# Ten weight buffers instead of six, with the combine factors reloaded into them, and four output buffers

### What does this kernel compute?

```python
logits = jnp.einsum('bmd,npd->bmnp', x, phi_n)
D = jax.nn.softmax(logits, axis=1)
C = jax.nn.softmax(logits.reshape(bsz, m, n * p), axis=-1)
Xs = jnp.einsum('bmd,bmnp->bnpd', x, D)
hdn = _layernorm(Xs, ln_g[:, None, :], ln_b[:, None, :])
hdn = jnp.einsum('bnpd,ndh->bnph', hdn, w1) + b1[:, None, :]
hdn = jax.nn.gelu(hdn, approximate=False)
Ys = jnp.einsum('bnph,nhd->bnpd', hdn, w2) + b2[:, None, :]
Y = jnp.einsum('bsd,bms->bmd', Ys.reshape(bsz, n * p, d), C)
```

### What was edited?

`NW` goes from 6 to 10. The load of pair 6 is issued in the last image's turn, behind the last move of image 6 and a wait for the last attention projection; pairs 7, 8 and 9 are issued behind the last moves of image 7 (before, pairs 0 to 5 were issued ahead of that, and pair 6 when TensorE was done with pair 0). From then on the load of pair p + 10 is issued when TensorE is done with pair p, so the last load is issued in the turn of pair 21.

The room comes from the combine factors of images 0 to 5, which have no buffers of their own any more. Images 0 and 1 are reloaded in the turn of pair 16 into the two `LT` buffers, images 2 to 5 in the turns of pairs 22 to 25 into `wbuf[2]` to `wbuf[5]`, whose last weights have been used by then. `NY` goes from 2 to 4: the copy of pair p waits for the move of pair p - 4. Some tensors of the first phase are declared in another order; the first hunk with "..." stands for that.

```diff
--- before.py
+++ after.py
@@ -51,7 +51,7 @@
     EPS = 1e-5
     EPS_NORM = 1e-6
     PAIRS = NX // 2
-    NW = 6
+    NW = 10
     OWN = 4
     CHUNKS = 3
     QUARTERS = 4
@@ -129,29 +129,29 @@
...
@@ -1163,6 +1163,9 @@
             if "a" in parts:
                 pool_rstd(pool, i, mv2, ve2, rs2, mv2_ready, ve2_ready, rs2_ready, xn2_ready)
 
+        def load_combine(sp, i):
+            sp.dma_start(CT_all[i][:, :, :].rearrange("p j t -> p (j t)"), ct_d[i]).then_inc(ct_loaded[i], 16)
+
         def move_xs(sp, i, k):
 
             sp.wait_ge(xs_ready, i * 4 + k + 1)
@@ -1186,7 +1189,7 @@
 
         phase_a.close()
         NT = 4
-        NY = 2
+        NY = 4
         STAT_LEAD = 16
 
         BATCHES = [range(0, 4), range(4, GE)] + [range(j * GE, (j + 1) * GE) for j in range(1, SJ)]
@@ -1206,7 +1209,10 @@
 
         STORED = B - 2
         COMBINED = [0, *range(STORED, B), *range(1, STORED)]
-        CT_all = [sb(f"CT_all{i}", [128, SJ, TOK]) for i in range(STORED)] + [Td(i) for i in range(STORED, B)]
+        CT_SLOTS = 2
+        CT_all = [LT(LAST - 1), LT(LAST)]
+        CT_all += [w[:, 0:SJ * TOK].rearrange("p (j t) -> p j t", j=SJ) for w in wbuf[CT_SLOTS:CT_SLOTS + STORED - 2]]
+        CT_all += [Td(i) for i in range(STORED, B)]
 
         cys = [e[:, :].rearrange("q (i u f) -> q i u f", i=B, u=2)
                for e in [sb("cys0", [128, GX * YW])] + ein[0:QUARTERS - 1]]
@@ -1449,12 +1455,16 @@
                     if i >= 1:
                         for k in range(4):
                             move_xs(sp, i - 1, k)
+                            if i == B - 1 and k == 3:
+
+                                sp.wait_ge(proj_ready, B)
+                                load_w(sp, OWN + 2)
                         if i - 1 < STORED:
                             store_combine(sp, i - 1)
                 for k in range(4):
                     move_xs(sp, B - 1, k)
 
-                for p in range(OWN + 2, NW):
+                for p in range(OWN + 3, NW):
                     load_w(sp, p)
                 for p in range(PAIRS):
                     if p == 2:
@@ -1464,13 +1474,17 @@
                         load_w(sp, p + NW)
                     store_outputs(sp, p)
 
-                    i = p - (PAIRS - STORED)
-                    if i >= 0:
-                        if i == 0:
-                            for u in range(2):
-                                sp.wait_ge(CT_stored[u], STORED // 2 * 16)
-                        sp.dma_start(CT_all[i][:, :, :].rearrange("p j t -> p (j t)"), ct_d[i]
-                                     ).then_inc(ct_loaded[i], 16)
+                    if p == 16:
+                        sp.wait_ge(U_ready, B)
+                        sp.wait_ge(tpart_ready, B)
+                        for u in range(2):
+                            sp.wait_ge(CT_stored[u], STORED // 2 * 16)
+                        load_combine(sp, 0)
+                        load_combine(sp, 1)
+                    if PAIRS - NW <= p < PAIRS - NW + STORED - 2:
+
+                        sp.wait_ge(Y_ready, p + 1)
+                        load_combine(sp, p - (PAIRS - NW) + 2)
                 for n, i in enumerate(COMBINED):
                     sp.wait_ge(out_ready, n + 1)
                     sp.dma_start(out[i].rearrange("(t p) e -> p t e", t=2), h2_all[:, i, :, :]
```

More of the change, by code:

```diff
@@ L131, in vit_tower @@
         wproj = sbp(phase_a, "wproj", [128, GROUPS, EMB])
[L132 to L136, removed]
-        xT = [wbuf[1][:, u * KC * TOK:(u + 1) * KC * TOK].rearrange("p (k t) -> p k t", k=KC) for u in range(2)]
[L138 to L142, removed]
+        xT = [wbuf[1][:, u * KC * TOK:(u + 1) * KC * TOK].rearrange("p (k t) -> p k t", k=KC) for u in range(2)]
         qT = sbp(phase_a, "qT", [128, GROUPS, TOK], F32R)
@@ L154, in vit_tower @@
         PT = sbp(phase_a, "PT", [TT, 3, HEADS, TT])
+        phiT = sbp(phase_a, "phiT", [FC, 2, SJ, 128])
+        rest_sign = sbp(phase_a, "rest_sign", [128, 1])
+        phisum = sbp(phase_a, "phisum", [FC, 2, NPX])
+        phirs = sbp(phase_a, "phirs", [FC, 2, NPX])
+        parity = sbp(phase_a, "parity", [128, 1])
+        hb = sbp(phase_a, "hb", [TT, 2, EMB])
+        st1 = sbp(phase_a, "st1", [TT, 2, 6])
+        mv1 = sbp(phase_a, "mv1", [TT, 2, 2])
+        ve1 = sbp(phase_a, "ve1", [TT, 2])
+        rs1 = sbp(phase_a, "rs1", [TT, 2])
         turned = [sbp(phase_a, f"turned{part}", [128, 2, blocks, 32]) for part, blocks in enumerate(DEN_BLOCKS)]
```

### What did one profiled run look like?

One profiled execution on the slowest core, in us unless ns is written; L12 is line 12 of the kernel. 1 busy time (PEld: TensorE's weight loads), 2 busy tenths in 40 slices (PEclk: granted clock), 3 DMA queues, 4 the chain that ended last, 5 costly groups with the idle time before them and its releaser, 6 DMA issues.

```text
span 484.2 us, 10112 instructions; the slowest of 8 cores (475.6 to 484.2 us)
## 1 busy us (share of the span) xinstructions
PE 459.5 (95%) x3914; PEld 431.8 (89%) x3914; DVE 334.1 (69%) x881; ACT 233.0 (48%) x584; POOL 92.2 (19%) x110
## 2 busy tenths in 40 slices
PE   7799899999999999999998889899999988999997
PEld 7788799989989999899998869799998988999996
DVE  2497988979889798888966678756676567442521
ACT  1247384786758767668594453334333332434000
POOL 1160114105122151141501051401102012000000
PEclk9899999999999999999999999999999999999999
DMA  8710000703505014040187123899999999989011
GB/s 183 201 50 3 1 1 22 258 4 100 181 18 168 1 50 136 2 133 1 40 251 267 36 65 115 286 268 320 284 287 293 289 278 275 282 248 315 29 39 38
DMA packets 20615, 70.43 MB, mean 145 GB/s; under 512 B 2456, under 2 KB 13576, under 8 KB 16376
## 3 DMA queue, kind: packets, MB, share of 16 engines
q1 hardware_dynamic: 19320, 68.57, 47.3%
q10 hardware_dynamic: 1248, 1.22, 1.1%
HBM read 51.08 MB, written 6.08 MB: 118 GB/s over the span
## 4 chain that ended last, share of the span: by engine, by line
PE 75%; DVE 10%; issue 6%; ACT 4%; DMA 2%; POOL 2%; ACTq 0%; DVEq 0%; POOLq 0%
PE ps L1313 12%; PE ps L1281 9%; PE ps L1407 9%; PE ps L752 8%; PE ps L813 7%; PE ps L1294 5%; PE ps L416 4%; PE ps L494 4%; PE ps L530 3%; PE ps L787 2%; DMA xn<-in_tok 2%; PE ps L1263 2%; PE ps L515 2%; PE ps L457 2%; ACT S L571 2%
## 5 line engine op out<-in xcount | busy, mean ns | idle before, releaser
L1325 ACT ACTIVATE hid<-ps,b1T 128x128 f32<-128x128 f32 x192 | 53.0, 375 | 89.5 <-PE ps L1313 47.5
L571 ACT ACTIVATE S<-S,mn 99x99 f32<-99x99 f32 x192 | 61.8, 410 | 8.8 <-DVE mn L667 8.8
L1313 PE MATMUL ps<-wbuf,hid 128*128 128x192 f32 x384 | 65.5, 327 | 0.0
L1313 PEld LDWEIGHTS ps<-wbuf,hid 128*128 128x128 f32 x384 | 61.9, 190 | 0.5 <-issue 0.3
L1281 PE MATMUL ps<-xs,wbuf 128*128 128x128 f32 x384 | 50.1, 280 | 3.8 <-issue 3.8
L1281 PEld LDWEIGHTS ps<-xs,wbuf 128*128 128x128 f32 x384 | 45.8, 191 | 7.0 <-issue 4.9
L1373 DVE COPY ys<-ps 128x384 f32<-128x384 f32 x32 | 17.9, 558 | 48.0 <-DMA ein<-ys 37.5
L1132 POOL TENSOR_TENSOR Td<-LT,tok_bc 128x396 f32<-128x396 f32 x32 | 33.4, 1075 | 89.1 <-ACT tok_bc L833 89.1
L813 PE MATMUL ps<-xn,E 99*128 99x193 f32 x256 | 47.7, 329 | 1.9 <-ACT E L847 1.2
L752 PE MATMUL ps<-xn2T,phiT 96*128 96x198 f32 x256 | 47.0, 334 | 1.3 <-ACT xn2T L538 0.6
L752 PEld LDWEIGHTS ps<-xn2T,phiT 96*128 96x128 f32 x256 | 42.4, 190 | 2.7 <-ACT xn2T L538 2.3
(11 more groups left out here) (123 smaller groups left out, 789.3 us busy)
## 6 DMA issues: line engine op xcount, KB each, us to landing
wbuf<-in_w SPq DMA_DIRECT2D x32, 1152.0 KB, 11.1
ein<-xs SPq DMA_DIRECT2D x32, 192.0 KB, 2.7
combine_scratch<-Td SPq DMA_DIRECT2D x6, 792.0 KB, 4.5
CT_all<-combine_scratch SPq DMA_DIRECT2D x6, 792.0 KB, 7.3
ein<-ys SPq DMA_DIRECT2D x24, 193.0 KB, 9.0
wbuf<-in_xT SPq DMA_DIRECT2D x7, 594.0 KB, 6.8
cys<-ys SPq DMA_DIRECT2D x8, 193.0 KB, 8.2
out<-h_all SPq DMA_DIRECT2D x8, 148.5 KB
```

Of the source, the lines that this page charges most:

```text
L571: p = act.activation(s, s, ACT.Exp, bias=mn[:, t, n:n + 1], scale=-1.0)
L1313: mm = pe.matmul(ps[:, out_bank(p), u * EMB:(u + 1) * EMB], hid[p % 2][:, u, c, :], ew2[p % NW][:, u, c, :], start=(c == 0), stop=(c == HC ...
L1325: g = act.activation(hid[p % 2][:, u, m, :], ps[:, hidden_bank(p, u), m * 128:(m + 1) * 128], ACT.Gelu, bias=b1T[:, m, 2 * p + u:2 * p + u ...
```

### How long did it take before?

| what | value |
|---|---|
| time, median of 3 runs | 485.62 us (484.08 to 486.01) |
| profiled execution, its own time | 485.99 us |
| span of that execution, core 2, the slowest | 484.2 us |
| TensorE busy, core 2, share of the span | 459.5 us, 95% |
| two expert pairs on TensorE with no wait between (chain, core 2, L1294 at 326.22 to L1294 at 335.19 us) | 8.97 us |
| weight load, 1152 KB, issue to landing, median (from 285 us on) | 11.1 us |
| move of `ys`, 193 KB, issue to landing, median | 9.0 us |
| idle time of VectorE before the copy to `ys` (L1373), ended by a move of `ys`, core 2 | 37.5 us in 17 waits |
| TensorE's wait before the combine for the bias (L1391), core 1 | 2.1 us |
| idle chunk ("issue") before 304.55 us, ended by VectorE's copy to `ys`, core 2 | 2.50 us |
| combine on TensorE, core 2 | 438.82 to 480.77 us |

### What happened to the run time?

The edit saved 0.6% of the run time.

| | kernel before | changed kernel |
|---|---|---|
| time, median | 485.44 us (7 executions) | 483.05 us (481.45 to 485.33, 7 executions) |
| ratio, with 95% interval | | 0.994 (0.9915 to 0.9965) |
| the same once more, later | 484.99 us | 483.39 us, ratio 0.9971 (0.9953 to 0.9989) |
| profiled execution, time and slowest span | 485.99 us, 484.2 us (core 2) | 483.05 us, 481.3 us (core 0) |

The changed kernel is faster by 0.3 to 0.6%. A few executions in which the cores of a die ran at a lower clock (up to 554 us, of either kernel) still count in the medians, here and with the experiments, and are left out of the ratios and of everything else.

What follows compares the result with a forecast made beforehand. The prediction saw TensorE's expert stage almost without gaps beside full DMA engines, transfers falling slowly behind. Core 2's span, 484.2 - 3.8 = 480.4 us, plus 1.8 us between execution time and span, gave about 482.0 us, range 478.5 to 486.0.

Steps and rivals of the forecast that it cites:

- the stall that was to go: Core 2's three waits ahead of a pair's first matmuls in the expert stage, 3.8 us together, expected to go.
- Core 1: Its chain ran through the output buffers' moves, its combine waited 2.1 us for the bias; expected end near 478 to 480 us.
- the gaps of core 2: Expert stage: waits of 0.94, 1.43 and 1.42 us ahead of a pair's first matmuls, put down to transfers falling behind.
- VectorE's waits for moves: VectorE's 37.5 us of waits for output moves, said to be mostly off the path and taken by four output buffers.
- Four more buffers let a load be late by four pairs' time, 18 us: Expert-stage weight loads: four more pairs loaded around 265 to 300 us, so a load may be 18 us late before TensorE notices.
- the missing 2 to 3.5 MB: Expert-stage DMA shortfall: 20 to 30 GB/s over some 110 us, said to be less than the 4.7 MB loaded early.
- the way to the other side: Expert stage: deeper queue delays output moves, VectorE then TensorE stall 4 to 6 us, about 488 us; slower by over 0.5%: 0.11.
- Taking the gaps off the slowest core's span, 484.2 - 3.8 = 480.4 us: Core 2's span of 484.2 us loses its three waits, 3.8 us together, and becomes 480.4 us.
- The combine factors come earlier: Reload of the combine's factors: said to come earlier, when the last weights are in; no size given.

### Why was the prediction right or wrong?

The main cause, as far as it was shown: the change widened two limits that stood at nearly the same place in the expert stage (from the token maximum to the first matmul of the combine). VectorE waited for output buffers (37.5 us of idle time on the slowest core), and its turned inputs then reached TensorE late, with gaps of 0.94, 1.43 and 1.42 us. Close behind stood the weight loads. With four output buffers alone the kernel took 485.8 us, as before (485.6 us), and six cores waited up to 3.8 us for weights; the stage took 128.6 us as the mean of the cores. With the early loads and two output buffers it took 492.2 us. With both it took 483.2 us, with a stage of 126.9 us, and 2.5 us less than with four output buffers alone in the same series (483.4 and 485.8 us).

Two things keep this from being the whole account. With the changed kernel's buffers and the old order of transfers the time was 484.2 us, with a standard error of 0.6 us, so the times show 1.0 us for the new order of transfers by itself, and that is not clear of the scatter; only the stage of the traced executions (128.6 and 126.9 us) speaks for it. And against the kernel before the traced stages are only 0.6 us shorter in the mean, and about 0.9 us of the gain lie ahead of the stage, where the cause was not found.

*The time.* 482.0 us was forecast, 483.05 us was measured, and the direction was right, as was the reading that the stage runs with full DMA engines and that only small gaps can be won. That the number came so close is in part luck: the stall that was to go came back on another core, and an earlier start that stands nowhere in the sum made up for it, as told below. Core 1, whose combine waited 2.1 us for the bias, has no such wait any more and ended at 477.0 us (478 to 480 us forecast).

*The step that failed: the gaps of core 2 were read as late transfers of weights.* The gaps of 0.94, 1.43 and 1.42 us stand ahead of the first matmuls of a pair, and the prediction took them for the transfers that fall behind, and so for something that earlier loads cure. The same wait point also covers the turned inputs. The weights had landed 6.1, 5.4 and 6.0 us before TensorE started on them. With the early loads and two output buffers, gaps of 1.02, 1.43 and 1.02 us stand ahead of the same pairs on the slowest core, with weights that had been there for 25 to 30 us; with four output buffers and the old loads no core has one. VectorE is at work for 5.00 of 5 us around each of the last two gaps, after 3.25 and 3.17 us of idleness that a move ended, and TensorE starts behind its third instruction. Where weights really are late, as in the kernel before with four output buffers, the trace names them, and the wait stands at another place: ahead of the halves (L1294), the first matmuls of the odd pairs, whose loads have the least time (14.5 us from issue to need in the one shown).

*VectorE's waits for moves were called mostly off the path.* Most of the 37.5 us are, but not those in the turns with a bias. These made the gaps on core 2. The prediction gave the four output buffers almost no share; with two of them the same early loads cost 6 us.

*Four more buffers let a load be late by four pairs' time, 18 us.* This held for the loads: the longest took 24.9 us on the slowest core, every load of a pair from 6 on landed 9.4 us or more before its first matmul in that execution, and the only wait for weights that a trace names is in kernels with the old lead. But the prediction set the missing 2 to 3.5 MB against the loads' slack alone. The output moves stand in the same queue, they too took up to 23.3 us, and they have four pairs' time, 18 us. So VectorE still waited 18.5 us on core 0 (37.5 us on the slowest core before), and TensorE stalled once, near 400 us, at a cost of 5.0 us: gaps of 0.78 and 2.09 us, 0.5 us of slow restart behind them and 1.6 us at the lower clock. This is the way to the other side that the prediction named, moves that take over four pairs' time and a stall of 4 to 6 us: it came, but on single cores, and the kernel was not slower for it.

*Taking the gaps off the slowest core's span, 484.2 - 3.8 = 480.4 us.* The gaps were 3.8 us long, but each also slowed the matmuls behind it by some 0.2 us, and core 2's stage was 5.0 us over its floor. More than that, the time is that of the slowest of eight cores, and in the changed kernel another core had a stall of the same 5.0 us. The slowest span came to 481.3 us, and what it gained over 484.2 us in this pair of executions was a start 3.0 us earlier. Over all executions the mean core gained 2.5 us, from 480.4 to 477.9 us.

*The combine factors come earlier, which was given no cost.* They very likely have one. Two of the six reloads (1.6 MB) come in turn 16, in the middle of the stage and not when the last weights are in, as the prediction had it. With these two put into turns 26 and 27, seven of eight cores of the traced execution ran the stage at its floor, 125.7 to 125.8 us. That this makes the kernel faster was not shown (482.7 against 483.2 us, within the scatter).

What stays open beside the 0.9 us ahead of the stage and the share of the new layout: why executions of one kernel still differ by 4 us and more. With the two reloads late, the traced execution (480.8 us) has next to no stall, others took up to 485.8 us, and no trace of a long one was there to look at.

### What carries over to other kernels?

A wait without a named releaser, at a point that covers two things, must be settled by what the other engines do in the microseconds before it, before it is put into a sum. Where one queue carries both large loads and small moves, a deeper prefetch of the loads lengthens every move, so the buffers behind the moves have to grow with it: more output buffers alone brought nothing, earlier loads with two output buffers cost 6 us, and the whole change won 2 to 2.4 us. And with eight cores the time is that of the worst, so removing one core's gap is worth only what the next core has left.

### What did the runs show of the hardware?

In the kernel before, three gaps of 0.9 to 1.4 us on core 2, each some ten microseconds or more from the next, left TensorE's granted clock at 1.00. In the changed kernel two gaps of 0.78 and 2.09 us, 3 us from the start of one to the start of the other, came before a granted clock of 0.60 and 0.54 in the two stretches of 2 us behind them, at a cost of about 1.6 us. In a second execution of the same kernel one gap of 2.09 us by itself left core 1 at 1.00, and core 6, with a gap of 0.3 us some 2 us ahead of its 2.09 us, fell to 0.71, 0.50 and 0.93. The Trainium skill gives 1.2 GHz for the idle and 2.4 GHz for the busy array in "TensorE: Matmul & The Clock Gate", section "Part 1: The HAM clock gate (the "warmup" mystery)"; 0.54 of the full clock over 2 us agrees with nearly all of it spent at the lower one.

With four output buffers in place of two and the same loads in the same order, the median weight load on the slowest traced core went from 11.1 to 12.5 us, and the longest on any core from 13.1 to 18.7 us. So taking a wait off one engine can lengthen transfers that it has nothing to do with; that the issuing engine had been paced by the same wait is the likely reason, and was not tested.
